# The end of the first attention: whole and part-done row tiles in turn, in place of all whole ones first

## The chip, the cores and the metric

The kernel runs on the 8 cores of one Trainium2 chip. Each core has a TensorE (PE, matrix products into PSUM), a VectorE (DVE), a ScalarE (ACT), a GpSimd (POOL) and a SyncE (SP) that here only issues DMAs. The cores work on their own rows of the batch and exchange nothing. The metric is the device time of the slowest core, in microseconds (us).

## The reference, cut to what matters

One hybrid layer on x of shape 8 x 2048 x 1024; each core takes one 2048 x 1024 sequence. Four residual parts follow each other:

```python
x = x + _L0_attn_a_ref(_layernorm(x), w_in, b_in, w_out, b_out)
x = x + _L0_ffn_ref(_layernorm(x), gate_W, W1, b1, W2, b2, Ws1, bs1, Ws2, bs2, route_scale)
x = x + _L0_attn_b_ref(_layernorm(x), ...)
x = x + _L0_ffn_ref(_layernorm(x), ...)
# inside _L0_attn_a_ref:
q, k, v = jnp.split(x_proj, 3, axis=-1)
att = jax.nn.softmax(jnp.einsum('blhd,bmhd->blmh', q, k) * scale, axis=2)
opt = jnp.einsum('blmh,blhd->blhd', att, v).reshape(b, l, d)
return opt @ w_out.T + b_out
```

The attention sum over m touches only `att`, so each row's `v` is scaled by the row's softmax total, and the costly part is the scores. The change lies where `opt @ w_out.T + b_out` is added to x, the next layernorm is made, and the gate of the first mixture of experts is computed.

## The kernel before, in words

Rows are cut into 16 row tiles of 128 (`lt` 0 to 15) and the 16 heads into 8 pairs. Every engine has its own program, written out in a fixed order; semaphores join them. `a_oproj` counts finished half tiles of the output projection on PE, `a_res` counts their additions on DVE, and `ln_aggr`, `ln_rstd`, `ln_norm`, `ln_trans` and `ln_copy` count row tiles through the steps of the layernorm.

The output projection of a row tile is two halves of 512 columns (`n` = 2q and 2q+1 for the tile at place q of the row). A half takes seven products for the pairs 0 to 6, one for the bias and one for pair 7 (`last`, line 1108). While the scores of the last pair are still being computed, PE has already projected pairs 0 to 6 and the bias for row tiles 0 to 7 (line 1036) and DVE has added them to `stream`. So after the attention there are two kinds of tile. A **whole** tile (8 to 15) still needs all nine products in each half: `ahead` (lines 1098 to 1106: seven at L1103, the bias at L1105) and then `last` (L1114). A **part** tile (0 to 7) needs only the one product of `last`. The halves of the first two whole tiles (`ahead(0)` to `ahead(3)`) are computed before the loop, between the five jobs of `A_TAIL` that scale `v` of the last pair.

The list `TAIL_A` (line 29) gives the tile at each place q = 0 to 15. The same order runs through all engines:

- **PE**, loop at lines 1127 to 1135, step s: the projection of place s; then the gate products of place s-3 (`end_gate`, L676), which wait for its copy; then the eight transposes of place s-2 (`end_transpose`, L663), which wait for its norm and for the copy of place s-3, since all tiles use one PSUM bank for the transposes.
- **DVE**, lines 1820 to 1828: two additions to `stream` (L1825, one for each half, each waiting for its half), two halves of statistics (L633, L634) and their aggregate (L637), all of place q before place q+1.
- **ACT**, lines 1512 to 1516, step s: the reciprocal deviation of place s (`end_rstd`, L644, L646, L649), which waits for DVE's aggregate of place s, and only then the copy of the transposed place s-2 to `xnT` (`end_copy`, L669).
- **POOL**, line 847: the norm of place q (`end_norm`, L655), then the transposes can run.
- **SP**, `sync_ffn`: the first-stage weights of the shared expert, `ws1`, are loaded over the lower half of `woa` (the output weights), so it first waits until `a_oproj` is 16, when no `ahead` is left; then it stores the normed rows to `XN` (L758) place by place, and ahead of place 12 loads `ws2` over the upper half, when `a_oproj` is 32.

PSUM holds six halves for the projection (`bank(n)`, n modulo 6), so a half also waits for the addition of the half six before it. The gate's result for all 16 tiles is needed at once: ACT's sigmoid (L1520) waits for 16 `f_gl`, DVE's routing (`vector_route`, from L1850) waits for the sigmoid, and the experts' weights and rows are fetched by the indices that routing gives. PE goes on with the shared expert (L1166) when the last gate is done.

Of the kernel before, what the change touches and what calls it, by code (L numbers as in the profile page):

```python
# [25 lines left out]
NXS = 6  # L26


TAIL_A = [12, 13, 14, 15, 8, 9, 10, 11, *range(8)]


def ts(i, n=128):
    return slice(i * n, (i + 1) * n)


def build_nc():
# [34 lines left out]
    def dscr(name, shape, dtype=BF16):  # L71
        return nc.dram_tensor(name, shape, dtype, kind="Internal")
# [5 lines left out]
    Ws1_b = dscr("ws1_b", [128, 4, 8, 128]).ap()  # L78
# [7 lines left out]
    sm = {n: stack.enter_context(nc.semaphore(n)) for n in (  # L86
        "a_exp", "a_oproj", "a_pj", "a_pjm", "a_qk", "a_ratio", "a_recip",
        "a_red", "a_res", "a_sum",
        "b_av", "b_bias_ev", "b_bias_mm", "b_bvrow", "b_exp", "b_flip",
        "b_kev", "b_mul", "b_norm", "b_nullz", "b_ocp", "b_onorm", "b_oproj",  # L90
        "b_otr",
        "b_proj", "b_qev", "b_qk", "b_rec", "b_res", 
        "b_rstd", "b_sumsq", "b_var", "b_vev", "b_vlog",
        "b_vmm", "b_vones", "b_vrev", "b_wscaled", "c_ones", "c_rs",
# [90 lines left out]
    def cb(ar, off, shape):  # L185
        v = ar.ap()[:, off:off + int(np.prod(shape))]
        if len(shape) > 1:
            names = " ".join(f"d{i}" for i in range(len(shape)))
            v = v.rearrange(f"p ({names}) -> p {names}",
                            **{f"d{i}": s for i, s in enumerate(shape)})  # L190
        return v
# [52 lines left out]
    ws1 = cb(arB, 0, [4, 8, 128])  # L244
# [162 lines left out]
    for p_ in range(8):  # L407
        done_ = {}
        for at_, jobs_ in enumerate(
                PLAN[(0, 1, 2, 2, 2, 3, 4, 5)[p_]].split("/")):  # L410
            for w_ in jobs_.split():
# [8 lines left out]
                    A_EARLY[32 * p_ + at_ - 1].append(job_)  # L420
                elif to_ == 8:
                    A_ENDS[32 * p_ + at_].append(job_)
    A_TAIL = [("ratio", 7, 0)] + [("spread", 7, i) for i in (3, 2, 0, 1)]
    A_JOBS += A_TAIL
    A_INDEX = {x: k for k, x in enumerate(A_JOBS)}
    assert len(A_INDEX) == len(A_JOBS)
# [24 lines left out]
    def reds(v):  # L451

        return v + 1 - (v + 1) // 4
# [110 lines left out]
    def xrow(st, lt):  # L564

        if st == 0:
            return xn0[:, lt % 4, :]
        if st == 1:
            q = TAIL_A.index(lt)
            if q < 8:  # L570
                return arA.ap()[:, 16384 + 1024 * q:17408 + 1024 * q]
            return arC.ap()[:, ts(q - 8, 1024)] if q < 14 else (
                xn_tok[:, q - 14, :])
        if st == 2:
            return arC.ap()[:, ts((0, 1, 6, 7)[lt % 4], 1024)]
        return xtok[:, lt, :]
# [75 lines left out]
    def end_norm(v, st, q, lt):  # L652
        g = (st - 1) * 16 + q
        v.wait_ge(sm["ln_rstd"], g + 1)
        v.tensor_scalar(xrow(st, lt), stream[:, lt, :], endneg[:, lt:lt + 1],  # L655
                        endrstd[:, lt:lt + 1], op0=Alu.add, op1=Alu.mult
                        ).then_inc(sm["ln_norm"], 1)

    def end_transpose(t, st, q, lt):
        t.wait_ge(sm["ln_norm"], st * 16 + q + 1)  # L660
        t.wait_ge(sm["ln_copy"], st * 16 + q)
        for j in range(8):
            i = t.transpose(psB_bf[:, 3072 + j * 128:3200 + j * 128],  # L663
                            xrow(st, lt)[:, ts(j)], ident[:])
        i.then_inc(sm["ln_trans"], 1)
# [7 lines left out]
    def end_gate(t, st, q, lt):  # L673
        t.wait_ge(sm["ln_copy"], st * 16 + q + 1)
        for k in range(8):
            mm = t.matmul(psB[:, 1024 + lt * 8:1032 + lt * 8],  # L676
                          xnT[:, k, ts(lt)], gatesb[:, k, :],
                          start=(k == 0), stop=(k == 7))
        mm.then_inc(sm["f_gl"], 1)


    def sync_prog(e):
# [36 lines left out]
        for lt in range(8, NLT):  # L719
            e.dma_start(stream[:, lt, :], X[ts(lt), :]  # L720
                        ).then_inc(sm["d_xr"][2], 16)
        sync_ffn(e, 0)

        e.wait_ge(sm["d_tbl"], 16)
# [7 lines left out]
        for g in range(8, NGEN):  # L732
# [4 lines left out]
                                [[1, 128], [TW, 2], [1, n]])  # L737
                        ).then_inc(sm["d_eb"][g % 4], 16)
        sync_ffn(e, 1)
        e.wait_ge(sm["d_out"], NLT * 16)  # L740

    def sync_ffn(e, f):
        st = FFN_LN[f]
        e.wait_ge(sm["d_ffn_cast"], 288)
        if f == 0:
            e.wait_ge(sm["a_oproj"], 16)
            e.dma_start(ws1, Ws1_b).then_inc(sm["d_ws"], 16)
        for q in range(NLT):
            lt = TAIL_A[q] if f == 0 else q
            if q == 12:  # L750
                if f == 0:
                    e.wait_ge(sm["a_oproj"], 32)
                else:
                    e.wait_ge(sm["b_oproj"], 16)
                    e.dma_start(ws1, Ws1_b).then_inc(sm["d_ws"], 16)
                e.dma_start(ws2, Ws2_b).then_inc(sm["d_ws"], 16)
            e.wait_ge(sm["ln_norm"], st * 16 + q + 1)
            e.dma_start(XN[ts(lt), :], xrow(st, lt)).then_inc(  # L758
                sm["d_xh" if f == 0 and q < 4 else "d_xn"], 16)
        if f == 0:  # L760
            e.wait_ge(sm["d_xn"], XN_ROWS[0])
            e.wait_ge(sm["f_b1"], 1)
            e.dma_start(xn_tok[:], Ws2_b[:, 0:2, :]
                        ).then_inc(sm["d_ws"], 16)
            e.dma_start(cb(arD, 4096, [2, 1024]), Ws2_b[:, 2:4, :]
                        ).then_inc(sm["d_ws"], 16)
        for k in range(NTILE):
            e.wait_ge(sm["f_yev"], f * NTILE + k + 1)
            e.dma_start(YS[ts(TILE[k]), :], ysb[:, k % 4, :]
                        ).then_inc(sm["d_ys"][k % 4], 16)  # L770
# [41 lines left out]
    def gpsimd_attn_a(e):  # L812
# [33 lines left out]
        for q in range(NLT):  # L846
            end_norm(e, 1, q, TAIL_A[q])
        e.wait_ge(sm["a_red"], reds(255))
# [108 lines left out]
    def tensor_prog(e):  # L957
        e.wait_ge(sm["c_ones"], 1)
        e.matmul(psB[:, 0:1], ones1f[:], rsb, start=True, stop=True
                 ).then_inc(sm["p_pe"], 1)  # L960

        e.wait_ge(sm["c_rs"], 1)
        e.wait_ge(sm["p_dve"], 3)
        e.matmul(psB[:, 0:5], onesf, pcs[:, 0:5], start=True, stop=True
                 ).then_inc(sm["p_pe"], 1)
        e.wait_ge(sm["d_cast0"], 64)
        e.wait_ge(sm["p_dve"], 10)
        e.transpose(psB_bf[0:48, 1024:1152], rowt, ident[:]
                    ).then_inc(sm["p_pe"], 1)
        tensor_attn_a(e)  # L970
        tensor_ffn(e, 0)
        tensor_attn_b(e)
        tensor_ffn(e, 1)
# [13 lines left out]
    def tensor_attn_a(e):  # L987
# [77 lines left out]
        for v in range(256):  # L1065
# [16 lines left out]
            for half in range(2):  # L1082
                if 2 * v + half >= 3:
# [4 lines left out]
                         start=True, stop=True)  # L1088
# [3 lines left out]
                         start=True, stop=True).then_inc(sm["a_qk"], 1)  # L1092
            for x, part in A_PLAN[v]:
                job(*x, part)
        def bank(n):
            return (psA, psB)[n % 6 // 4][:, ts(n % 6 % 4, 512)]

        def ahead(n):
            lt, dc = TAIL_A[n // 2], n % 2
            if n >= 6:  # L1100
                e.wait_ge(sm["a_res"], n - 5)
            for pp in range(7):
                e.matmul(bank(n), vT[:, pp, ts(lt)], woa[:, pp, ts(dc, 512)],  # L1103
                         start=(pp == 0), stop=False)
            e.matmul(bank(n), ones1[:], boutR[0:1, ts(dc, 512)],  # L1105
                     start=False, stop=False)

        def last(n):
            lt, dc = TAIL_A[n // 2], n % 2
            if n % 8 == 0:  # L1110
                e.wait_ge(sm["a_pj"], A_INDEX[("spread", 7, lt // 4)] + 1)
            if n >= 16:
                e.wait_ge(sm["a_res"], n - 5)
            e.matmul(bank(n), vT[:, 7, ts(lt)], woa[:, 7, ts(dc, 512)],  # L1114
                     start=(n >= 16), stop=True).then_inc(sm["a_oproj"], 1)

        e.wait_ge(sm["a_exp"], 512)
        ahead(0)
        ahead(1)
        job(*A_TAIL[0])  # L1120
        ahead(2)
        job(*A_TAIL[1])
        job(*A_TAIL[2])
        ahead(3)
        job(*A_TAIL[3])
        job(*A_TAIL[4])
        for s in range(NLT + 3):
            for n in range(2 * s, min(2 * s + 2, 2 * NLT)):
                if 4 <= n < 16:
                    ahead(n)  # L1130
                last(n)
            if s >= 3:
                end_gate(e, 1, s - 3, TAIL_A[s - 3])
            if 2 <= s < NLT + 2:
                end_transpose(e, 1, s - 2, TAIL_A[s - 2])
# [1162 lines left out]
```

## Time and profile before

| | |
|---|---|
| median of 3 runs | 1765.62 us (1757.56 to 1825.96) |
| the profiled execution | 1753.17 us, span of its slowest core (core 6) 1751.4 us |
| spans of the 8 cores | 1706.0 to 1751.4 us |
| PE busy, of the span | 1443.8 us, 82% |
| DVE busy | 1100.0 us, 63% |
| ACT busy | 1066.8 us, 61% |
| POOL busy | 444.4 us, 25% |

The times of the runs are those of whole executions. The profile is one more execution, followed instruction by instruction; its times count from the first instruction of the core. A row of the timeline is: start, duration, engine, line of the kernel, operation, output and inputs, shapes, and how many like ones were merged; brackets at the end hold the idle time of the engine ahead of it and who ended it. "MATMUL psA<-arB,arA x7" is seven products whose result goes to the PSUM tensor psA. The stage of the change runs from about 605 us to 673 us of the span. The profile also lists the clock that TensorE was granted, as a share of 2.4 GHz; it is either 1.00 or 0.50 at any moment.

### The profile page before, as it was taken

The page shows a single profiled execution, that of the slowest core. Times are in us where ns is not written, and L with a number is a line of the kernel's source. Part 1 is how long each engine was busy: PE and PEld are TensorE (multiplying, and loading weights), DVE is VectorE, ACT ScalarE, POOL GpSimd, SP SyncE. Part 2 cuts the span into 40 slices and gives each one's busy share as a digit, 9 for nine tenths or more (in the row PEclk, how much of TensorE's full clock was granted, in tenths as well). Part 3 has the DMA queues.
Part 4 walks back from the last instruction along what each step waited for, and adds up shares of the span by engine and source line. Part 5 has one row for each costly group of instructions (what it writes and reads, how often), then busy time and mean ns, then how long its engine had stood idle before and what let it go on. Part 6 is the DMA issues. An engine that isn't in the chain of part 4 may idle for free.

```text
span 1751.4 us, 35725 instructions; the slowest of 8 cores (1706.0 to 1751.4 us)
## 1 busy us (share of the span) xinstructions
PE 1443.8 (82%) x11723; PEld 722.5 (41%) x11723; DVE 1100.0 (63%) x1841; ACT 1066.8 (61%) x1725; POOL 444.4 (25%) x455
## 2 busy tenths in 40 slices
PE   3799999999779988886888897888888979888870
PEld 1333333333222334554663444544444435566620
DVE  5478888888666666432336736877786965333357
ACT  1699999999999634122222667999996851222200
POOL 4200000000000031555644620000000215565361
PEclk9899999999987987999998899999999979999985
DMA  7565425524719222979875535556430127788788
GB/s 216 101 107 73 55 43 73 78 35 70 133 54 175 37 97 57 312 250 304 253 247 188 178 100 104 116 122 149 111 88 3 60 85 246 237 298 265 257 274 324
DMA packets 85728, 261.42 MB, mean 149 GB/s; under 512 B 24077, under 2 KB 28429, under 8 KB 77360
## 3 DMA queue, kind: packets, MB, share of 16 engines
q0 software_dynamic: 49376, 151.94, 37.1%
q1 hardware_dynamic: 33776, 98.81, 17.1%
q10 hardware_dynamic: 2400, 8.40, 1.2%
q8 instruction: 101, 1.65, 0.4%
q14 instruction: 75, 0.61, 0.1%
HBM read 339.59 MB, written 76.62 MB: 238 GB/s over the span
## 4 chain that ended last, share of the span: by engine, by line
PE 47%; ACT 16%; issue 13%; DVE 10%; DMA 9%; POOL 2%; another core or an unknown queue 1%; DVEq 0%; ACTq 0%; SPq 0%; POOLq 0%
PE psB L999 8%; ACT arC L1580 6%; PE psB L1203 6%; PE psA L1189 6%; PE psA L1085 5%; DMA xnT<-w_b,widx 4%; PE psB L1007 3%; PE psB L1085 3%; ACT xn_tok L1580 2%; PE psA L1269 2%; PE psA L1166 2%; DMA arA<-ys,arC 2%; ACT arC L1510 2%; PE psB L1036 2%; DMA arC<-w_b,widx 1%
## 5 line engine op out<-in xcount | busy, mean ns | idle before, releaser
L1537 ACT ACTIVATE arD<-psA,b1all 128x128 bf16<-128x128 f32 x312 | 89.2, 369 | 329.0 <-PE psA L1189 199.1
L1978 DVE COPY arA<-psB 128x1024 f32<-128x1024 f32 x78 | 95.5, 1225 | 234.3 <-PE psB L1203 213.1
L999 PE MATMUL psB<-xnT,arC 128*128 128x512 bf16 x768 | 203.8, 392 | 9.7 <-DVE arA L1732 3.7
L1580 ACT ACTIVATE arC<-psA 128x1024 bf16<-128x1024 f32 (+1 forms) x216 | 201.2, 1013 | 8.4 <-PE psA L1343 5.5
L2109 DVE TENSOR_TENSOR arD<-arC,arA 128x1024 bf16<-128x1024 bf16 (+3 forms) x240 | 141.0, 608 | 47.5 <-ACT arC L1580 45.1
L1510 ACT ACTIVATE arC<-psA 128x1024 f32<-128x1024 f32 x153 | 165.4, 1108 | 2.1 <-PE psA L1089 1.8
L1085 PE MATMUL psA<-arA 64*128 64x512 bf16 x342 | 128.2, 392 | 23.6 <-ACT arC L1510 6.5
L1343 PE MATMUL psA<-arA,arC 64*128 64x512 bf16 (+3 forms) x640 | 110.8, 352 | 43.0 <-ACT arC L1580 28.7
L1189 PE MATMUL psA<-arA,xnT 128*128 128x128 bf16 x1664 | 105.3, 221 | 21.7 <-DMA xnT<-w_b,widx 10.9
L1360 PE MATMUL psB<-arC,arD 128*128 128x65 bf16 x2176 | 117.2, 195 | 6.1 <-DVE xnT L2094 4.0
L1203 PE MATMUL psB<-xnT,arD 128*128 128x512 bf16 x416 | 105.8, 394 | 17.2 <-issue 9.5
L1089 PE MATMUL psA<-arB 64*128 64x512 bf16 x299 | 113.7, 395 | 0.0
L999 PEld LDWEIGHTS psB<-xnT,arC 128*128 128x128 bf16 x768 | 64.9, 99 | 110.8 <-issue 60.1
L1360 PEld LDWEIGHTS psB<-arC,arD 128*128 128x128 bf16 x2176 | 83.7, 98 | 63.9 <-issue 59.4
L1189 PEld LDWEIGHTS psA<-arA,xnT 128*128 128x128 bf16 x1664 | 97.1, 99 | 24.4 <-issue 23.8
L1732 DVE TENSOR_SCALAR arA<-psB,cst 128x512 bf16<-128x512 f32 x96 | 71.6, 748 | 41.3 <-PE psB L999 35.7
L823 POOL DMA_DIRECT2D arC<-w_inT_t x20 | 10.9, 545 | 334.3 <-PE psB L999 319.2
L882 POOL DMA_INDIRECT arA<-xn,arC x78 | 83.0, 1064 | 32.0 <-issue 26.8
L655 POOL TENSOR_SCALAR arA<-stream,Sa 128x1024 bf16<-128x1024 f32 x24 | 29.5, 1228 | 221.2 <-ACT Sa L649 221.2
L1510 ACT ACTIVATE arC<-psB 128x1024 f32<-128x1024 f32 x77 | 85.0, 1104 | 0.9 <-PE psB L1089 0.8
L1085 PEld LDWEIGHTS psA<-arA 64*128 64x128 bf16 x342 | 30.9, 93 | 123.5 <-issue 121.3
L1085 PE MATMUL psB<-arA 64*128 64x512 bf16 x170 | 66.6, 392 | 18.2 <-ACT arC L1505 10.3
(382 smaller groups left out, 3210.3 us busy)
## 6 DMA issues: line engine op xcount, KB each, us to landing
ys<-arA SPq DMA_DIRECT2D x78, 512.0 KB
stream<-x SPq DMA_DIRECT2D x32, 512.0 KB, 9.8
w_b<-W_t POOLq DMA_DIRECT2D x16, 1024.0 KB, 19.4
stream<-out_ln_b POOLq DMA_DIRECT2D x16, 512.0 KB, 9.1
arA<-tbl SPq DMA_DIRECT2D x8, 1024.0 KB, 7.6
out<-stream ACTq DMA_DIRECT2D x16, 512.0 KB
arC<-w_inT_t POOLq DMA_DIRECT2D x24, 256.0 KB, 5.8
xn<-arA SPq DMA_DIRECT2D x24, 256.0 KB, 2.2
```

The lines of the kernel that those rows point to most:

```text
L999: mm = e.matmul(ps, wring[:, j % 4, kk, :], xnT[:, kk, ts(lsub, 512)], start=(kk == 0), stop=(kk == 7))
L1085: e.matmul(abank(2 * v + half)[:, 0:512], qkb[own, p % 2, 0, ts(qt)], qkb[own, p % 2, 1, ts(2 * half, 512)], start=True, stop=True)
L1089: e.matmul(abank(2 * v + half)[:, 512:1024], qswap(p)[other, ts(qt)], kswap(p)[other, ts(half, 512)], start=True, stop=True).then_inc(sm[" ...
L1189: mm = e.matmul(psA[:, (j % 2) * 512 + m * 128: (j % 2) * 512 + m * 128 + 128], w1r[j % 3][:, o:o + 128], xT[:, j % 2, k, :], start=(k == ...
L1203: mm = e.matmul(psB[:, (j % 2) * 1024 + dc * 512: (j % 2) * 1024 + dc * 512 + 512], hd[:, j % 2, hc, :], w2r[j % 3][:, o:o + 512], start=( ...
L1343: mm = e.matmul(sbank(n)[:, h, at:at + w], kT[64 * h:64 * h + 64, ts(tt)], qT[64 * h:64 * h + 64, p, c * 512 + q0:c * 512 + 512], start=Tr ...
L1360: mm = e.matmul(obank(g)[:, i, 65 * h:65 * h + 65], pring[:, r % 4, h, o:o + 128], vA[:, tt, 0:65], start=(tt == 0 and h == 0 and i % 2 == 0),
L1510: e.activation(etile[u % 5], abank(u), AF.Exp, bias=-CSTAB, scale=0.125).then_inc(sm["a_exp"], 1)
L1537: i = e.activation(hd[:, j % 2, m, :], psA[:, (j % 2) * 512 + m * 128: (j % 2) * 512 + m * 128 + 128], AF.Gelu, bias=b1all[:, TILE[j], m:m ...
L1580: e.activation(eslot[r % 4][:, :, a:512], sbank(n)[:, :, a:512], AF.Exp, bias=-CSTAB, scale=0.125).then_inc(sm["b_exp"], 1)
L1978: e.tensor_copy(ysb[:, j % 4, :], psB[:, (j % 2) * 1024:(j % 2) * 1024 + 1024]).then_inc(sm["f_yev"], 1)
L2109: i = e.tensor_tensor(pring[:, r % 4, :, at:at + w], eslot[r % 4][:, :, at:at + w], ebv(g, max(0, 512 * c - 128 * tt), w), Alu.mult)
```

## The change

The order of the places is another one, and what depends on it follows: `A_TAIL` scales row tiles 0 to 3 of `v` ahead of 8 to 11, `last` tests the tile's number in place of the place's, and SP stores nine places before it loads `ws1`, since whole tiles now remain up to place 11.

```diff
-TAIL_A = [12, 13, 14, 15, 8, 9, 10, 11, *range(8)]
+TAIL_A = [12, 13, 14, 15, 0, 8, 1, 9, 2, 10, 3, 11, 4, 5, 6, 7]
...
-    A_TAIL = [("ratio", 7, 0)] + [("spread", 7, i) for i in (3, 2, 0, 1)]
+    A_TAIL = [("ratio", 7, 0)] + [("spread", 7, i) for i in (3, 0, 2, 1)]
...
         e.wait_ge(sm["d_ffn_cast"], 288)
-        if f == 0:
-            e.wait_ge(sm["a_oproj"], 16)
-            e.dma_start(ws1, Ws1_b).then_inc(sm["d_ws"], 16)
         for q in range(NLT):
             lt = TAIL_A[q] if f == 0 else q
+            if f == 0 and q == 9:
+                e.wait_ge(sm["a_oproj"], 24)
+                e.dma_start(ws1, Ws1_b).then_inc(sm["d_ws"], 16)
...
         def last(n):
             lt, dc = TAIL_A[n // 2], n % 2
-            if n % 8 == 0:
+            if n % 2 == 0:
                 e.wait_ge(sm["a_pj"], A_INDEX[("spread", 7, lt // 4)] + 1)
-            if n >= 16:
+            if lt < 8:
                 e.wait_ge(sm["a_res"], n - 5)
             e.matmul(bank(n), vT[:, 7, ts(lt)], woa[:, 7, ts(dc, 512)],
-                     start=(n >= 16), stop=True).then_inc(sm["a_oproj"], 1)
+                     start=(lt < 8), stop=True).then_inc(sm["a_oproj"], 1)
...
-                if 4 <= n < 16:
+                if n >= 4 and TAIL_A[n // 2] >= 8:
                     ahead(n)
                 last(n)
```

On PE the first place that differs is place 4. In the piece below (minus is before, plus is the changed kernel) the rows at L676 and L663 are the gate of place 1 with the transposes of place 2, and, after the projection, the gate of place 2 with the transposes of place 3.

```order
 L676 MATMUL psB<-cstb,xnT 128x8 x8
 L663 MATMUL psB<-identb,arA 128x128 x8
-L1103 MATMUL psA<-arB,arA 128x512 x7
-L1105 MATMUL psA<-arD,ones 128x512
-L1114 MATMUL psA<-arB,arA 128x512
-L1103 MATMUL psA<-arB,arA 128x512 x7
-L1105 MATMUL psA<-arD,ones 128x512
-L1114 MATMUL psA<-arB,arA 128x512
+L1114 MATMUL psA<-arB,arA 128x512 x2
 L676 MATMUL psB<-cstb,xnT 128x8 x8
 L663 MATMUL psB<-identb,arA 128x128 x8
```

Eighteen products between two groups of transposes became two. The other end of the exchange is at places 9 and 11, where two products became eighteen; here is place 11, behind the gate of place 7:

```order
 L676 MATMUL psB<-cstb,xnT 128x8 x8
 L663 MATMUL psB<-identb,arC 128x128 x8
-L1114 MATMUL psB<-arB,arA 128x512 x2
+L1103 MATMUL psB<-arB,arA 128x512 x7
+L1105 MATMUL psB<-arD,ones 128x512
+L1114 MATMUL psB<-arB,arA 128x512
+L1103 MATMUL psB<-arB,arA 128x512 x7
+L1105 MATMUL psB<-arD,ones 128x512
+L1114 MATMUL psB<-arB,arA 128x512
 L676 MATMUL psB<-cstb,xnT 128x8 x8
 L663 MATMUL psB<-identb,arC 128x128 x8
```

Places 4, 6, 8 and 10 are now part tiles and 5, 7, 9 and 11 whole ones. The number of products is the same. On SP the load of `ws1` (arB, line 747 before and 749 now) moved behind nine of the sixteen stores:

```order
-L747 DMA arB<-ws_b 128x4096
 L758 DMA xn<-arA 128x1024 x8
-L758 DMA xn<-arC 128x1024 x4
+L758 DMA xn<-arC 128x1024
+L749 DMA arB<-ws_b 128x4096
+L758 DMA xn<-arC 128x1024 x3
 L756 DMA arB<-ws_b 128x4096
```

The load of `ws2` (L756) kept its place between the twelfth and the thirteenth store. DVE, ACT and POOL run the same instructions in the same order; only the tiles they name differ.

## Rows read from the trace of the kernel before

**Rows 1.** Page: the chain that ended last, shares by engine

```profile
PE 47%; ACT 16%; issue 13%; DVE 10%; DMA 9%; POOL 2%; another core or an unknown queue 1%; DVEq 0%; ACTq 0%; SPq 0%; POOLq 0%
```

**Rows 2.** Timeline of DVE: additions, statistics, aggregate, at places 0, 1, 3, 7 and 11

```profile
606.87 1.28 DVE L1825 SCALAR_TENSOR_TENSOR stream<-psA,stream 128x512 f32<-128x512 f32 x2
...
609.77 1.26 DVE L1825 SCALAR_TENSOR_TENSOR stream<-psA,stream 128x512 f32<-128x512 f32 x2
...
617.18 0.69 DVE L1825 SCALAR_TENSOR_TENSOR stream<-psA,stream 128x512 f32<-128x512 f32 x1 [0.62 <-PE psA L1114]
...
637.47 0.69 DVE L1825 SCALAR_TENSOR_TENSOR stream<-psA,stream 128x512 f32<-128x512 f32 x1 [1.46 <-PE psA L1114]
...
639.65 0.21 DVE L637 BATCH_NORM_AGGREGATE lnmv<-bnst 128x2 f32<-128x12 f32 x1
...
649.88 1.29 DVE L1825 SCALAR_TENSOR_TENSOR stream<-psB,stream 128x512 f32<-128x512 f32 x2 [0.60 <-PE psB L1114]
```

**Rows 3.** Timeline of PE, places 7 (whole), 8, 9 and 12 (part)

```profile
632.45 0.61 PE L663 MATMUL psB<-identb,arA 128*128 128x128 bf16 x8
632.90 1.67 PE L1103 MATMUL psA<-arB,arA 128*128 128x512 bf16 x7
...
636.97 0.39 PE L1114 MATMUL psA<-arB,arA 128*128 128x512 bf16 x1
637.20 0.34 PE L676 MATMUL psB<-cstb,xnT 128*128 128x8 bf16 x8
637.40 0.61 PE L663 MATMUL psB<-identb,arA 128*128 128x128 bf16 x8
637.84 0.59 PE L1114 MATMUL psB<-arB,arA 128*128 128x512 bf16 x2
641.60 0.35 PE L676 MATMUL psB<-cstb,xnT 128*128 128x8 bf16 x8 [3.16 <-ACT xnT L669]
641.83 1.01 PE L663 MATMUL psB<-identb,arA 128*128 128x128 bf16 x8
642.64 1.06 PE L1114 MATMUL psA<-arB,arA 128*128 128x512 bf16 x2
...
651.26 1.01 PE L663 MATMUL psB<-identb,arC 128*128 128x128 bf16 x8
652.07 1.06 PE L1114 MATMUL psA<-arB,arA 128*128 128x512 bf16 x2
```

**Rows 4.** Timeline of ACT: copy of place 1; deviation of place 7, copy of place 5

```profile
620.16 1.00 ACT L669 ACTIVATE xnT<-psB 128x1024 bf16<-128x1024 bf16 x1
...
639.96 0.30 ACT L644 ACTIVATE Sa<-lnmv,epsb 128x1 f32<-128x1 f32 x1 [3.44 <-DVE lnmv L637]
...
640.45 1.01 ACT L669 ACTIVATE xnT<-psB 128x1024 bf16<-128x1024 bf16 x1
```

**Rows 5.** Windows: stretch, length, busy PE PEld DVE ACT POOL, PEclk, DMA share, GB/s

```profile
636.00:638.00 2.00, 2.00 (x23) 1.06 (x22) 0.54 (x2) 0.51 (x1) 0.97 (x1) 1.00 0.00 0
638.00:640.00 2.00, 0.44 (x3) 0.00 (x0) 1.79 (x5) 0.04 (x1) 0.00 (x0) 0.97 0.54 57
640.00:642.00 2.00, 0.40 (x11) 0.43 (x11) 1.90 (x4) 1.46 (x4) 1.20 (x1) 0.50 0.81 209
...
674.00:676.00 2.00, 2.00 (x6) 0.74 (x5) 0.72 (x3) 0.96 (x2) 0.00 (x0) 0.50 0.05 9
676.00:678.00 2.00, 2.00 (x7) 0.76 (x6) 1.42 (x6) 1.17 (x1) 0.00 (x0) 0.65 0.00 0
```

**Rows 6.** Timeline of PE: start of place 4; the last gate and what follows

```profile
617.61 0.61 PE L663 MATMUL psB<-identb,arA 128*128 128x128 bf16 x8
618.05 1.67 PE L1103 MATMUL psA<-arB,arA 128*128 128x512 bf16 x7
...
672.96 0.35 PE L676 MATMUL psB<-cstb,xnT 128*128 128x8 bf16 x8 [1.27 <-ACT xnT L669]
673.17 9.15 PE L1166 MATMUL psA<-xnT,arB 128*128 128x512 bf16 x32
```

**Rows 7.** Timeline of SP: the two weight loads

```profile
637.44 0.33 SPq L747 DMA_DIRECT2D arB<-ws_b  x1
...
663.57 0.32 SPq L756 DMA_DIRECT2D arB<-ws_b  x1
```

**Rows 8.** Timeline of DVE: the start of the routing

```profile
675.07 0.28 DVE L1850 TENSOR_SCALAR arD<-arD,rs_b 128x128 f32<-128x128 f32 x1 [8.91 <-ACT arD L1520]
```

**Rows 9.** Spans and clocks of the dies

```profile
die 0 (median of its cores): 1717.6 us, clock 0.939
die 1 (median of its cores): 1745.2 us, clock 0.935
```

## The prediction

> **What bounds the kernel now.** I read the page's chain first: PE holds the largest share, and no other engine much over a third of PE's [rows 1]. That is an average over stages, so the stage of the change has to be read by itself, in the timelines of DVE, PE and ACT and in the windows.
>
> The stage has two parts. While the tiles are whole ones, PE sets the pace: from the transposes ahead of place 7's products at 632.45 us to the next transposes at 637.40 us [rows 3] are 4.95 us for a tile, and DVE idles 1.46 us ahead of an addition because PE has not made the half yet [rows 2]. DVE alone would need 2.90 us for a tile (606.87 to 609.77 us, places 0 and 1, where the products lay ready) [rows 2]. When the part tiles begin, PE has little to do, and something else shows: right after place 8's two products PE idles 3.16 us until ACT has made a copy [rows 3]. That wait is not ACT's slowness. ACT's copy of place 5 stands behind the deviation of place 7, and that one waited 3.44 us for DVE's aggregate of place 7 [rows 4]. So the places are tied in a ring that spans two of them: the second addition of place s, its aggregate, its deviation, the copy of place s-2, the gate of s-2, the transposes of s-1, the products of place s+2, the additions of place s+2.
>
> **The ring in numbers,** at full clock, with a whole tile at s+2, which was never exposed before. Second addition of place 7 at 637.47 to the end of its aggregate at 639.86 (639.65 + 0.21): 2.39 us [rows 2]. From there to the start of the copy at 640.45: 0.59 [rows 4]. To the gate at 641.60: 1.15; gate to transposes, 641.60 to 641.83: 0.23 [rows 3]. Transposes to the first product, 632.45 to 632.90: 0.45. First product to the start of the last one, 632.90 to 636.97: 4.07 [rows 3]. Last product to the second addition, 636.97 to 637.47: 0.50 [rows 2, 3]. The sum is 9.38 us for two places.
>
> **The change part by part.** (1) Order of the tiles. Places 0 to 3 are as before, and so are 12 to 15 (part tiles). In places 4 to 11 four whole and four part tiles, first the four whole ones, now come in turn: part at 4, 6, 8, 10, whole at 5, 7, 9, 11. The time from place 3's second addition (617.18) to place 11's (two additions from 649.88 for 1.29 us, so the second starts at 649.88 + 1.29 - 0.69 = 650.48) was 33.3 us [rows 2]. Now this stretch is the ring four times, 3 to 5, 5 to 7, 7 to 9, 9 to 11, each with a whole tile's products in it: 4 x 9.38 = 37.5 us. The products of the part tile between them are ready early and hide nothing, since PE works in order and the whole tile's products stand behind the gate that waits for ACT. That is +4.2 us. Before, while whole tiles followed each other, PE never reached a gate ahead of its copy, so the ring (9.38 us) lay under its own work (2 x 4.95 = 9.90 us); a short tile between two long ones lets PE catch up with the copy and wait.
>
> (2) TensorE's clock. In each round of the ring PE has 4.95 us of work for the whole tile's step and about 1.1 us for the part tile's (637.20 to 637.84 for gate and transposes, and some 0.45 for two products [rows 3]), so it stands still for about 9.4 - 6.05 = 3.3 us in one piece, after the part tile's products. The one such piece before, 3.16 us, brought the granted clock from 1.00 to 0.50 (2.4 to 1.2 GHz) within it: 0.97 in the window from 638 us, 0.50 in the next [rows 3, 5]. It cost little, as only part tiles followed. Now a whole tile follows. How long the low level lasts under steady work I take from the stage's end: PE works without a pause from 672.96 us [rows 6]; the clock is still 0.50 up to 676, and the mean of 0.65 from 676 to 678 us puts the rise at 677.4 [rows 5]. So 4.4 us of work run at half speed, and 2.2 us are lost. From both sides: nothing, if the clock holds; and at most the doubling of the transposes and products, 0.45 + 4.3 = 4.7 us, if it stays low. I take 2.2 us, nearest to the only rise that the rows show. In the first round the pause is shorter: place 4's two products start where the seven did, at 618.05 [rows 6], end by 618.5, and the gate follows the copy of place 1, 620.16 + 1.15 = 621.3 [rows 4], so 2.8 us. I count that round half: 3.5 x 2.2 = +7.7 us.
>
> The Trainium skill (TensorE: Matmul & The Clock Gate, section HAM oscillation) says that a loop of short bursts of products with waits between them pays the return from half clock anew in every turn. It speaks against this change. By that rule all four rounds pay; the sum by it would be 4.2 + 4 x 2.2 = +13.0 us. The trace shows such a fall once, at the 3.16 us pause.
>
> (3) The scaling jobs of `A_TAIL`: the same four spreads ahead of all additions on DVE, in another order: 0. (4) `last` now waits on `a_pj` for every tile, 12 waits more. They are met long before; a part tile without that wait (place 9) and one with it (place 12) show the same step from transposes to product in the timeline, 0.81 us at place 9 (641.83 to 642.64) and at place 12 (651.26 to 652.07) [rows 3]. I cost them at 0; were each 0.05 us in the ring, 0.4 us.
>
> (5) `ws1`. It went out at 637.44 us, 36 us ahead of PE's use at 673.17 [rows 6, 7]. Now it waits for place 11's products, which by the sum come some 12 us after the 650 us that they had [rows 2], so at about 662 us, behind nine stores that no longer wait for it. Queued behind its wait on SP are the stores of places 9 to 11, which nobody reads before the routing. `ws2` goes out behind place 15's products, as before (663.57), with the same 9.6 us to PE's use, and the 1 MB of `ws1` has 12 us ahead of `ws2`. The work of places 12 to 15 covers both: 0. If that cover were gone, a load that starts at place 11's end would still have some 22 us.
>
> (6) What follows. The last four places and the way from them to the last gate (650.48 to 672.96, 22.5 us) stay. The gate feeds sigmoid and routing, for which DVE already idles 8.91 us [rows 8], so the delay passes whole into the experts' fetches; nothing there runs on its own clock that could swallow it.
>
> **Sum:** 4.2 + 7.7 = +11.9 us on every core alike. The profiled execution took 1753.17 us; with it 1765.1. It lay 12 us under the median of 1765.6 that the runs give, and 4 us under the lowest. One of the three runs is far above the others, so the median leans high. I forecast from 1760, the middle between the profile's time and the median: 1772 us.
>
> **The rivals.** A, the clock holds through the pauses: only the ring counts, +4.2 us, 1764 us. For it: the low level is granted by what PE did before, and a pause could fall so that it isn't noticed. Against it: 3.3 us in a row is more than the pause that did it. B, the clock never comes back in the stage: 4.2 + 4 x 4.7 = +23 us, 1783 us. Against it: 4.4 us of work were enough at the stage's end, and a whole tile's step at half clock takes 9 us. C, faster: the ring does not hold PE back and the exchange balances PE with DVE. PE needs 6.05 us for a pair at full clock, so places 4 to 11 would take 24.2 us in place of 33.3, -9 us, 1751 us. The point that decides is the copy: if ACT could copy place s-2 without DVE's aggregate of place s, this would be the result; the 3.44 us wait ahead of L644 [rows 4] says it can't. D, nothing to measure: the delay is swallowed, or is within what runs differ, 1760 us; the cores' spans differ by 45 us, the medians of the dies by 28 us [rows 9], though the slowest core sets the time and has no slack of its own.
>
> **How the numbers follow.** My forecast, +8 to +17 us: 0.60. A: 0.15. B: 0.08. C: 0.07. D: 0.10. The range for 8 in 10 leaves out C's full gain and the far end of B and adds what medians of three runs move: 1757 to 1788 us. Two per cent, about what a measurement of this kernel can tell from no change, is 35 us, more than any of the cases; only a run of disturbed executions or an unseen second cost reaches it: slower by over 2% 0.03, faster 0.01, within 0.96.
>
> **What would show it.** In the changed kernel's timeline: additions of places 5, 7, 9 and 11 some 11 us apart; PE idle about 3 us ahead of the gates that follow a part tile; the clock at 0.50 in windows from about 620 us on and changing several times up to 662; the last gate about 12 us later after the first addition than the 66.1 us of before (606.87 to 672.96). If the windows show 1.00 throughout, A holds. If the additions of two places are 6 us apart, the ring was wrong. A wait of L1166 for a DMA would show (5) wrong.

## The result and the profile after

The changed kernel is slower by 0.66%: ratio of its times to those of before 1.0066, 95% interval 1.004 to 1.0092, some 11.6 us of 1760. Its profiled execution took 1770.46 us, with a span of 1768.7 us on core 1; before it was 1753.17 and 1751.4. The median over all 24 executions is 1794.03 us (1761.29 to 1868.38), with 1779.15 for 24 of the kernel before. Both medians include executions in which the cores of one die were granted a lower clock, and move with their share, so the change is read from the ratio, which leaves them out.

From now on the stage is measured on all eight cores alike: from the first addition of place 0 to the start of the last product of the last gate. Its middle part goes from the second addition of place 3 to that of place 11.

| | places 3 to 11 | place 11 to last gate | stage |
|---|---|---|---|
| before, 8 cores | 32.7 to 33.3 us | 22.6 to 22.7 | 65.7 to 66.3 |
| changed, 6 cores | 44.7 to 45.1 | 22.4 to 22.5 | 77.6 to 77.8 |
| changed, 2 cores | 43.3 | 22.6 | 76.2 to 76.3 |

Core by core the stage is 9.9 to 12.2 us longer (the two of 76.2 to 76.3 us have the 9.9 and 10.0), about the size of the whole loss, and all of it lies between places 3 and 11. The timeline of DVE on core 1, the slowest, shows the additions of places 3, 5, 7, 9 and 11, which answer to [rows 2]:

```profile
618.75 0.69 DVE L1825 SCALAR_TENSOR_TENSOR stream<-psA,stream 128x512 f32<-128x512 f32 x1 [0.62 <-PE psA L1114]
...
627.57 0.69 DVE L1825 SCALAR_TENSOR_TENSOR stream<-psB,stream 128x512 f32<-128x512 f32 x1 [3.54 <-PE psB L1114]
629.72 0.69 DVE L1825 SCALAR_TENSOR_TENSOR stream<-psB,stream 128x512 f32<-128x512 f32 x1 [1.46 <-PE psB L1114]
...
640.77 0.69 DVE L1825 SCALAR_TENSOR_TENSOR stream<-psA,stream 128x512 f32<-128x512 f32 x1 [1.46 <-PE psA L1114]
...
651.44 0.69 DVE L1825 SCALAR_TENSOR_TENSOR stream<-psA,stream 128x512 f32<-128x512 f32 x1 [1.46 <-PE psA L1114]
...
663.50 0.69 DVE L1825 SCALAR_TENSOR_TENSOR stream<-psB,stream 128x512 f32<-128x512 f32 x1 [1.79 <-PE psB L1114]
```

From 618.75 to 629.72, 640.77, 651.44 and 663.50 are four rounds of 10.97, 11.05, 10.67 and 12.06 us. DVE, which idled at most 1.5 us for a half before, now waits 3.54 us for the first half of place 5. PE's timeline of the same core says why; here are two rounds (places 4 to 7), which answer to [rows 3, 6]:

```profile
619.17 0.61 PE L663 MATMUL psB<-identb,arA 128*128 128x128 bf16 x8
619.61 0.59 PE L1114 MATMUL psA<-arB,arA 128*128 128x512 bf16 x2
622.89 0.34 PE L676 MATMUL psB<-cstb,xnT 128*128 128x8 bf16 x8 [2.68 <-ACT xnT L669]
623.12 0.61 PE L663 MATMUL psB<-identb,arA 128*128 128x128 bf16 x8
623.56 2.83 PE L1103 MATMUL psB<-arB,arA 128*128 128x512 bf16 x7
...
627.26 1.72 PE L1103 MATMUL psB<-arB,arA 128*128 128x512 bf16 x7
...
630.10 0.59 PE L1114 MATMUL psA<-arB,arA 128*128 128x512 bf16 x2
633.86 0.34 PE L676 MATMUL psB<-cstb,xnT 128*128 128x8 bf16 x8 [3.16 <-ACT xnT L669]
634.09 0.97 PE L663 MATMUL psB<-identb,arA 128*128 128x128 bf16 x8
634.86 3.02 PE L1103 MATMUL psA<-arB,arA 128*128 128x512 bf16 x7
```

Behind the two products of each part tile PE stands still, 2.68 us at place 4 and 3.16 us at place 6, until ACT has copied. And the first seven products of the whole tile then take 2.83 and 3.02 us, in place of 1.67 [rows 3]. The windows of core 1 (columns as in [rows 5]) show the clock that goes with it:

```profile
622.00:624.00 2.00, 1.11 (x18) 0.90 (x19) 1.79 (x4) 0.74 (x1) 1.19 (x1) 0.98 0.00 0
624.00:626.00 2.00, 2.00 (x6) 0.61 (x4) 0.03 (x1) 1.50 (x4) 1.12 (x1) 0.50 0.35 131
626.00:628.00 2.00, 2.00 (x7) 0.61 (x7) 0.43 (x1) 0.00 (x0) 0.08 (x1) 0.67 0.35 131
...
632.00:634.00 2.00, 0.14 (x6) 0.17 (x7) 1.90 (x4) 1.50 (x4) 1.03 (x1) 1.00 0.00 0
634.00:636.00 2.00, 2.00 (x19) 1.31 (x17) 0.90 (x3) 0.91 (x4) 0.31 (x2) 0.54 0.35 131
...
656.00:658.00 2.00, 2.00 (x12) 1.16 (x11) 0.61 (x2) 1.19 (x4) 0.43 (x1) 0.50 0.00 0
658.00:660.00 2.00, 2.00 (x6) 0.47 (x4) 0.00 (x0) 0.31 (x1) 0.77 (x1) 0.50 0.00 0
```

The clock (the number after the five engines) falls to 0.50 in or just behind each pause and comes back while the whole tile is projected, four times; in the kernel before it fell once, at 639.87 us, and stayed low while only part tiles ran [rows 5]. Behind the stage nothing new waits: DVE idles 8.87 us ahead of the routing (8.91 before, [rows 8]), and L1166, which uses `ws1` (issued at 663.47 us), starts at 686.06 us right behind the last gate, without a wait.

### The profile page after: what moved, and what is told of

Read it like the earlier page. It is cut to its first block, busy times and chain, and to the rows that moved or that the text cites. A ratio compares the mean times of both kernels' runs of the same rounds, so it can differ in the third digit from the quotient of the medians.

```text
span 1768.7 us, 35737 instructions; the slowest of 8 cores (1718.8 to 1768.7 us)
## 1 busy us (share of the span) xinstructions
PE 1456.0 (82%) x11723; PEld 727.7 (41%) x11723; DVE 1101.9 (62%) x1841; ACT 1066.0 (60%) x1725; POOL 446.4 (25%) x455
## 4 chain that ended last, share of the span: by engine, by line
PE 50%; ACT 16%; issue 12%; DVE 10%; DMA 8%; POOL 2%; another core or an unknown queue 1%; ACTq 0%; DVEq 0%; SPq 0%; POOLq 0%
PE psB L999 8%; ACT arC L1580 6%; PE psA L1189 6%; PE psB L1203 6%; PE psA L1085 5%; PE psA L1166 3%; PE psB L1007 3%; DMA arC<-w_b,widx 3%; PE psB L1085 3%; DMA xnT<-w_b,widx 2%; ACT xn_tok L1580 2%; PE psA L1269 2%; DMA arA<-ys,arC 2%; PE psB L1036 2%; ACT arC L1510 2%
## 5 line engine op out<-in xcount | busy, mean ns | idle before, releaser
L1085 PE MATMUL psA<-arA 64*128 64x512 bf16 x342 | 128.3, 393 | 22.5 <-ACT arC L1510 6.3
L1189 PE MATMUL psA<-arA,xnT 128*128 128x128 bf16 x1664 | 111.9, 225 | 30.0 <-DMA xnT<-w_b,widx 12.6
L1189 PEld LDWEIGHTS psA<-arA,xnT 128*128 128x128 bf16 x1664 | 101.4, 101 | 36.6 <-issue 35.7
```

The costliest lines, as they stand in the source:

```text
L1085: e.matmul(abank(2 * v + half)[:, 0:512], qkb[own, p % 2, 0, ts(qt)], qkb[own, p % 2, 1, ts(2 * half, 512)], start=True, stop=True)
L1189: mm = e.matmul(psA[:, (j % 2) * 512 + m * 128: (j % 2) * 512 + m * 128 + 128], w1r[j % 3][:, o:o + 128], xT[:, j % 2, k, :], start=(k == ...
```

## The experiments

The theory is that of the prediction: a ring over two places, closed by ACT's order (the copy of place s-2 behind the deviation of place s), and TensorE's half clock behind the pause that the ring makes. The rivals: the moved `ws1` and the added waits; the ring alone, with the clock a mere companion; alternation as such, wherever the work stands. The stage of before is that of the table, 65.7 to 66.3 us; ratios are to the kernel before. A diff is against the changed kernel, but for `e4_copy_whole` and `e6_fill_before`, which start from the kernel before.

**All other edits without the order** (`e1_rest`).

```diff
-TAIL_A = [12, 13, 14, 15, 0, 8, 1, 9, 2, 10, 3, 11, 4, 5, 6, 7]
+TAIL_A = [12, 13, 14, 15, 8, 9, 10, 11, *range(8)]
```

> The changed kernel's every other edit with the order of row tiles of before (whole tiles 12 to 15, 8 to 11, then 0 to 7): ws1 loaded behind nine stores, a wait on a_pj for every tile, the scaling jobs in the order 3, 0, 2, 1. Theory (the order of whole and part tiles makes the whole loss, through a ring of two places and the clock): ratio to before 1.000, within 0.002, and 66 us from the first addition of the stage to its last gate, as before. Rival (the late ws1, the stores that now start early, or the twelve more waits cost something): if they made the loss, the ratio is 1.004 to 1.007 and the stage is over 70 us, or PE waits for a DMA ahead of L1166.

Measured: ratio 1.0008 (0.9966 to 1.0049), stage 65.6 to 66.3 us on all cores. The timeline of SP on core 4 shows that here too `ws1` goes out late, behind nine stores, 23 us ahead of PE's use at 674.46 us, for which PE does not wait for a DMA:

```profile
646.40 0.32 SPq L758 DMA_DIRECT2D xn<-arC  x1
651.23 0.32 SPq L749 DMA_DIRECT2D arB<-ws_b  x1
651.64 4.63 SPq L758 DMA_DIRECT2D xn<-arC  x3
```

These edits cost nothing that the stage or the time shows, and the interval leaves out the 1.0066 of the changed kernel. The loss is the order's.

**The clock held up, the ring kept** (`e2_fill`).

```diff
                 last(n)
+            if s in (4, 6, 8, 10):
+                for _ in range(14):
+                    e.matmul(psB[:, 1152:1536], ident[:], cstb[:, 200:584],
+                             start=True, stop=True)
```

> The changed kernel, with 14 extra products of 384 columns into unused PSUM columns behind the two products of the part tiles at places 4, 6, 8 and 10, which nothing reads, so that PE works through most of each pause (14 x about 0.17 = 2.4 us of the 2.7 to 3.2). Theory (the ring costs 4.2 us, the fall of the clock the rest): the granted clock stays at 1.00 up to place 11, the time from the second addition of place 3 to that of place 11 falls from 44.7 us (changed kernel, six cores; 43.3 on two) to 37.5, and the ratio to before is about 1.0025, 7 us under the changed kernel. Rival (the clock is a side effect and the ring alone is longer than worked out): the stretch stays above 42 us though the clock is 1.00, or grows because the extra products stand in the way.

Measured: places 3 to 11 in 37.7 us on all eight cores, stage 70.0 to 70.3 us, ratio 1.0026 (0.9978 to 1.0075). In PE's timeline of core 0 the extra products (L1134) fill the pause, 0.41 and 0.88 us of it remain, and the seven products of the whole tile are back at 1.67 us:

```profile
619.78 0.59 PE L1114 MATMUL psA<-arB,arA 128*128 128x512 bf16 x2
620.21 2.44 PE L1134 MATMUL psB<-cstb,identb 128*128 128x384 bf16 x14
623.05 0.34 PE L676 MATMUL psB<-cstb,xnT 128*128 128x8 bf16 x8 [0.41 <-ACT xnT L669]
623.40 0.61 PE L663 MATMUL psB<-identb,arA 128*128 128x128 bf16 x8
623.84 1.67 PE L1103 MATMUL psB<-arB,arA 128*128 128x512 bf16 x7
...
632.54 0.34 PE L676 MATMUL psB<-cstb,xnT 128*128 128x8 bf16 x8 [0.88 <-ACT xnT L669]
```

The windows of the same core, of 10 us each, with the clock behind the five engines:

```profile
630.00:640.00 10.00, 9.12 (x72) 4.80 (x70) 6.05 (x12) 3.00 (x8) 2.39 (x2) 1.00 0.15 54
640.00:650.00 10.00, 9.11 (x72) 4.77 (x71) 6.18 (x12) 3.33 (x10) 2.39 (x2) 1.00 0.14 52
```

This splits the loss: 37.7 - 33.3 = 4.4 us are the ring (4.4 to 5.0 by the core), and 43.3 to 45.1 less 37.7 = 5.6 to 7.4 us are the half clock. The larger part of the loss is thus not the length of the ring but the half clock that stands behind the pauses. PE does more work here, and the stage is 6 to 8 us shorter. The interval of the ratio alone would not part this kernel from the changed one; the stage does.

**The ring opened on ACT, order as changed** (`e3_copy_alt`).

```diff
-            if s < NLT:
-                end_rstd(e, 1, s, TAIL_A[s])
             if s >= 2:
                 end_copy(e, 1, s - 2, TAIL_A[s - 2])
+            if s < NLT:
+                end_rstd(e, 1, s, TAIL_A[s])
```

> The changed kernel with one exchange on ACT: in each step the copy of place s-2 is issued ahead of the deviation of place s, so it no longer waits for DVE's aggregate of place s. Theory (that order closes the ring): the pauses of 3 us ahead of the gates go, the clock stays at 1.00 up to place 11, places 3 to 11 take 24 to 27 us in place of 44.7, the stage 56 to 59 us in place of 77.6, ratio to before 0.993 to 0.996. Rival (PSUM banks or the norm on POOL hold PE back, not ACT's order): the stage stays above 70 us and the ratio above 1.003.

Measured: stage 57.2 us on all cores, ratio 0.9925 (0.9889 to 0.9961), just under the 0.993 to 0.996 expected. The clock stays at 1.00 up to place 11. Places 3 to 11 take 28.2 us, more than the 24 to 27 expected, and the way from place 11 to the last gate 18.7 us in place of 22.4 to 22.6. The timeline of PE on core 7, one round, shows what is left:

```profile
622.90 0.59 PE L1114 MATMUL psA<-arB,arA 128*128 128x512 bf16 x2
624.33 0.34 PE L676 MATMUL psB<-cstb,xnT 128*128 128x8 bf16 x8 [0.83 <-ACT xnT L669]
624.56 0.61 PE L663 MATMUL psB<-identb,arA 128*128 128x128 bf16 x8
625.00 1.67 PE L1103 MATMUL psA<-arB,arA 128*128 128x512 bf16 x7
...
629.50 0.61 PE L663 MATMUL psB<-identb,arA 128*128 128x128 bf16 x8
629.95 0.59 PE L1114 MATMUL psB<-arB,arA 128*128 128x512 bf16 x2
631.38 0.34 PE L676 MATMUL psB<-cstb,xnT 128*128 128x8 bf16 x8 [0.83 <-ACT xnT L669]
```

A round is 7.05 us (624.33 to 631.38), with 0.83 us of waiting for the copy of transposes made just before: there is one PSUM bank for them, and the two products of a part tile are too short to cover the copy. One exchange of two calls turned a loss of 11 us into a gain of 9 us in the stage.

**The same exchange in the kernel before** (`e4_copy_whole`). The edit is that of `e3_copy_alt`.

> The kernel before with the same exchange on ACT (copy of place s-2 ahead of the deviation of place s). Theory: PE still sets the pace while the tiles are whole ones (4.95 us each), and DVE afterwards (2.9 us each in place of 3.3), so the stage shortens from 66 to about 63 us, ratio 0.998. Together with the run of the alternating order it shows whether alternation is worth something once the ring is open: theory 5 to 8 us, rival (alternation is never worth anything) none.

Measured: stage 60.3 to 60.5 us, ratio 0.9932 (0.9894 to 0.997). I had expected 63 us. Places 3 to 11 gave the 31.3 us worked out (4.95 a whole tile, then DVE's 2.9), but the rest, from place 11 to the last gate, fell from 22.7 to 18.7 us, where the expected 63 us leave some 21: with the exchange DVE adds a part tile every 2.88 us without a pause, though the clock is at 0.50 over the last four places here too, and from the additions of place 15 to the last gate it takes 7.5 us in place of 9.8, since the last copies no longer stand behind the last deviations. In the timeline of DVE on core 7, places 12 to 15:

```profile
650.20 1.26 DVE L1825 SCALAR_TENSOR_TENSOR stream<-psA,stream 128x512 f32<-128x512 f32 x2
653.08 1.26 DVE L1825 SCALAR_TENSOR_TENSOR stream<-psA,stream 128x512 f32<-128x512 f32 x2
655.96 1.26 DVE L1825 SCALAR_TENSOR_TENSOR stream<-psB,stream 128x512 f32<-128x512 f32 x2
658.84 1.26 DVE L1825 SCALAR_TENSOR_TENSOR stream<-psA,stream 128x512 f32<-128x512 f32 x2
```

With the ring open, alternation is worth 31.3 - 28.2 = 3.1 us in the stage, under the 5 to 8 expected. The four pauses of 0.83 us are 3.3 us of that; without them (`e7_half_copy` below, 24.1 us) it is 7.2. The two ratios are too close to tell.

**In turn by twos** (`e5_pairs`).

```diff
-TAIL_A = [12, 13, 14, 15, 0, 8, 1, 9, 2, 10, 3, 11, 4, 5, 6, 7]
+TAIL_A = [12, 13, 14, 15, 0, 1, 8, 9, 2, 3, 10, 11, 4, 5, 6, 7]
```

> The changed kernel with the tiles in turn by twos: places 4 to 11 hold tiles 0, 1, 8, 9, 2, 3, 10, 11 (part, part, whole, whole, twice). As many whole and part tiles as in the changed kernel, but only two returns from part to whole tiles in place of four. Theory (each return of a whole tile behind a pause costs a ring exposed and a piece at half clock): the stage, 77.6 us changed and 66 us before, comes to 70 to 73 us, and the ratio to before is about 1.003. Rival (any mixing costs the same, since a part tile always stands ahead of its own pause): it stays at 76 to 78 us, ratio 1.006.

Measured: stage 70.7 to 70.8 us on five cores and 72.2 to 72.3 on three; places 3 to 11 in 38.1 to 39.3 us. The clock fell twice ahead of whole tiles in place of four times. Four executions give no interval for the ratio. With the same tiles and the same kinds of step, half as many returns cost about half as much: 4.4 to 6.6 us of the stage, core by core, in place of 9.9 to 12.2.

**The clock held up in the kernel before** (`e6_fill_before`).

```diff
                 last(n)
+            if 8 <= s < 16:
+                for _ in range(14 if s == 8 else 5):
+                    e.matmul(psB[:, 1152:1536], ident[:], cstb[:, 200:584],
+                             start=True, stop=True)
```

> The kernel before with extra products of 384 columns, which nothing reads, behind the part tiles' two products: 14 at place 8 and 5 at each of places 9 to 15, so that TensorE's clock need not fall. It prices the half clock where only part tiles run. Theory (with part tiles alone the ring at full clock, 2.4 + 0.6 + 1.2 + 0.2 + 0.4 + 0.3 + 0.5 = 5.6 us for two places, lies under DVE's 5.8 us, where at half clock it is 6.5): the clock stays at 1.00, the time from place 11's second addition to the last gate falls from 22.6 to about 20.5 us, the stage from 66 to 63 us, ratio 0.998. Rival (the extra products stand in the way of the gates): stage 66 us or more.

Measured: stage 63.6 us, 11 to last gate 21.2 us, places 3 to 11 in 31.9 to 32.1 us; the clock fell only after the last addition, for 6.8 us. So the half clock costs 2 to 3 us even where only part tiles run: from the additions of one part tile to those of the second behind it DVE took 6.5 to 6.8 us before and takes 5.9 to 6.2 here, nearer to its own pace of 5.8. Expected were 20.5 and 63. Four executions again give no interval for the ratio.

**The changed kernel again** (`e0_after`, no edit).

> The changed kernel once more, beside the two others on the same chip. Theory: stage 76.2 to 77.8 us as in its first profile, by where the falls of the clock lie; ratio to before 1.0066, within 0.003. Rival (the first ratio was a matter of the chip it ran on): a ratio under 1.002.

Measured: stage 77.5 to 77.8 us on five cores, 76.2 to 76.3 on three, as in the first profile. The split of the cores is again by whether the clock fell in the first pause. Its four executions give no interval, so of the time itself this run says nothing and the rival is not answered by it; the stage repeats.

**Half a whole tile moved into the pause** (`e8_half_ahead`).

```diff
-                if n >= 4 and TAIL_A[n // 2] >= 8:
+                if n >= 4 and TAIL_A[n // 2] >= 8 and not (
+                        n % 2 == 0 and TAIL_A[n // 2 - 1] < 8):
                     ahead(n)
                 last(n)
+            if s + 1 < NLT and TAIL_A[s] < 8 <= TAIL_A[s + 1]:
+                ahead(2 * s + 2)
```

> The changed kernel, with the first half's eight products of each whole tile that follows a part tile (places 5, 7, 9, 11) issued ahead of the gate for which PE waits, in place of behind the transposes. ACT's order stays. Theory (the whole tile's products stand inside the ring behind the wait): half of them move into the pause, the ring falls from 9.4 to about 7.3 us, the pause to about 1.2 us, the clock stays at 1.00 up to place 11, places 3 to 11 take 29 to 30 us in place of 43 to 45, the stage about 62 us; ratio 0.9975. Rival (the alternation itself costs, wherever the products stand): places 3 to 11 over 37 us.

Measured: places 3 to 11 in 29.8 us and a stage of 62.7 us on six cores. The two others (32.0 us, and 65.7 to 65.8) were granted a clock of 0.81 until it fell in the last four places, a level that the profile of the kernel before has on no core; their stage also began 43 us later. Ratio 0.9998 (0.9958 to 1.0038); the expected 0.9975 lies within. In the timeline of PE on core 1 the eight products stand ahead of the wait, which shrank to 1.33 us:

```profile
623.71 0.59 PE L1114 MATMUL psA<-arB,arA 128*128 128x512 bf16 x2
624.14 1.67 PE L1103 MATMUL psA<-arB,arA 128*128 128x512 bf16 x7
625.75 0.39 PE L1105 MATMUL psA<-arD,ones 1*128 1x512 bf16 x1
627.47 0.34 PE L676 MATMUL psB<-cstb,xnT 128*128 128x8 bf16 x8 [1.33 <-ACT xnT L669]
```

Alternation with the same ACT order is 3.0 to 3.6 us shorter in the stage than before once half of the long work stands in the pause. So alternation as such is not what costs.

**Both** (`e7_half_copy`: the edits of `e3_copy_alt` and `e8_half_ahead`).

> The same, with the exchange on ACT too (copy of place s-2 ahead of the deviation of place s). The run with that exchange alone took 7.05 us for two places (28.2 for places 3 to 11), of which PE idled 0.83 us waiting for the copy of transposes that it had just made. Theory (that second, shorter ring through the one PSUM bank of the transposes is what is left): the 0.83 us go, two places take PE's 6.2 us, places 3 to 11 25 us, the stage 54 us, ratio 0.991. Rival (DVE or PSUM banks hold it): still 28 us, ratio 0.9925.

Measured: places 3 to 11 in 24.1 us, stage 53.1 us, on all eight cores; ratio 0.9941 (0.9909 to 0.9972). In the timeline of PE on core 3 the gate comes without a wait, and a round is 6.02 us (621.50 to 627.52), the 6.05 us of PE's own work that the prediction gives for a pair of tiles:

```profile
621.50 0.35 PE L676 MATMUL psB<-cstb,xnT 128*128 128x8 bf16 x8
621.71 0.61 PE L663 MATMUL psB<-identb,arA 128*128 128x128 bf16 x8
622.15 0.38 PE L1114 MATMUL psB<-arB,arA 128*128 128x512 bf16 x1
...
627.52 0.35 PE L676 MATMUL psB<-cstb,xnT 128*128 128x8 bf16 x8
```

The stage is 13 us shorter than before and 23 to 25 us shorter than in the changed kernel, by the order of instructions alone. In whole executions `e3_copy_alt`, `e4_copy_whole` and `e7_half_copy` beat the kernel before by intervals that exclude 1.00, and so the changed one, which is slower than it; they can't be ranked among each other: stages of 57.2, 60.4 and 53.1 us differ by 0.2% to 0.4% of the time, less than the intervals are wide.

## Why the forecast of the change held and that of the time did not

**The sign and the size of the change held.** Forecast +11.9 us, measured 0.66%, some 11.6 us, and +9.9 to +12.2 us in the stage, core by core. It was the case with the chance of 0.60, and it lies within the two per cent that had 0.96.

**The ring held.** Worked out as 9.38 us a round and 37.5 us for four; with the clock held up, measured 37.7. That ACT's order closes it was argued from the 3.44 us wait ahead of L644 and is now shown by `e3_copy_alt`.

**The clock held as a mechanism and as a sum, but not in its two factors.** Forecast 3.5 x 2.2 = 7.7 us; measured 5.6 to 7.4. On six cores it was 4 returns at some 1.8 us each (7.0 to 7.4), so too few rounds times too much for one came near by luck; on core 1 the rounds of 10.97, 11.05, 10.67 and 12.06 us, less 9.4, are 1.3 to 2.7 us each. The first pause, of 2.8 us by forecast and 2.68 by the trace, was counted half because it was shorter than the one in [rows 3]. It brought the clock down on 6 of 8 cores. On the two others it fell in the second pause and stayed low for 6.8 us there in place of 3.4, and the stage was 1.3 to 1.6 us shorter, rather than 2.2. The rule of the Trainium skill (TensorE: Matmul & The Clock Gate, section HAM oscillation), by which each turn pays, came true on those six cores; with it the sum was +13.0, 1 to 2 us above what they show. The second to fourth pauses brought the clock down on all cores. That the half clock "cost little" while only part tiles followed was taken too lightly: `e6_fill_before` puts it at 2 to 3 us. It changed nothing in the sum, since places 12 to 15 are at half clock in both kernels.

**The other terms.** `ws1`, the waits and the scaling jobs came to 0 (`e1_rest`), the last four places stayed (22.4 to 22.6 us for 22.6 to 22.7), and the delay passed on whole into the routing.

**What failed is the base,** the step "I forecast from 1760, the middle between the profile's time and the median: 1772 us", and the range that "adds what medians of three runs move". By the ratio the changed kernel lies 1.0066 above before, so against the base of 1760 the forecast of 1772 has the right distance. But the measured median is 1794.03 us, above the upper end, 1788. Of the 22 us between forecast and median, 19 are the base, since the kernel before has 1779.15 us over 24 executions in place of 1760, and 3 are the distance of the two medians, 14.9 us for 11.9. For one and the same kernel, that of before, the medians of five sets of executions were 1765.62 (3 of them, which are also in the 24), 1779.15 (24), 1769.71 (35), 1762.92 (19) and 1795.87 us (7): they differ by 33 us. The range allowed 11 us above the +17 of the forecast, worked out from three executions, and I took the one at 1826 us for an accident that only tilts the median.

**Rivals.** A (the clock holds) is 1764 us and was refuted by the windows; it is what `e2_fill` makes. B (never back) fell too: the clock returned within each whole tile. C (faster) did not occur. Its condition, a copy that need not wait for DVE's aggregate, was met in `e3_copy_alt`, and the stage fell by 9 us, the number that C had named, but not where C had it: places 3 to 11 gave 4.5 to 5.1 us of it (28.2 in place of C's 24.2), the last four places, which C left as they were, the other 4. The 24.2 us came only with `e7_half_copy` (24.1). D fell by the interval.

## What to carry to other kernels

When engines hand tiles on in a fixed order, look for the in-order queue that ties place s-2 to place s (here two calls in one ACT loop), add up the ring, and compare it with the work that covers it: 9.4 us lay hidden under 9.9 us of long tiles and was exposed by 6.1 us of mixed ones. Balancing long and short steps helps only once a round of the ring is shorter than what a long and a short tile take together in the unbalanced order, here 33.3 / 4 = 8.3 us: with 9.4 us the alternation lost even at full clock (`e2_fill`), with 7.4 (`e8_half_ahead`) and 7.05 us (`e3_copy_alt`) it was a gain. And a pause on TensorE is to be priced by what stands behind it: the half clock that followed one 3.16 us pause cost 2 to 3 us over all eight short tiles of the kernel before, and 1.3 to 2.7 us for each long tile in the changed one.

## What the runs showed of the hardware

- A pause of 2.68 us in products brought the granted clock from 2.4 to 1.2 GHz on 6 of 8 cores (`e0_after`: 5 of 8), one of 3.16 us on all; pauses of 0.83 us (`e3_copy_alt`, places 3 to 11) and 1.33 us (`e8_half_ahead`) between stretches of work did not.
- Products that nobody reads can shorten a stage: 56 extra ones, of 2.44 us for each 14, took 6 to 8 us off it (`e2_fill`; the ratios of whole executions, 1.0026 and 1.0066, have intervals that overlap), by keeping the clock at 1.00 through the pauses.
- The stage repeats to 0.3 us between cores that have the same pattern of clock, over kernels and runs, while 24 whole executions of the changed kernel ran from 1761 to 1868 us. For a change of this size the stage in one profile tells more than they do.
